# A gated product moved from VectorE to ScalarE and GpSimd, in a two-layer recurrent kernel

### Which function is being tuned?

```python
def _L0_ffn_ref(x, w1_w, w1_s, w2_w, w2_s, h1_w, h1_s, h2_w, h2_s, w3_w, w3_s):
    h = jax.nn.silu(_tlin(x, w1_w, w1_s)) * _tlin(x, w2_w, w2_s)      # z
    h = jax.nn.gelu(_tlin(h, h1_w, h1_s), approximate=False)
    h = jax.nn.gelu(_tlin(h, h2_w, h2_s), approximate=False)
    return _tlin(h, w3_w, w3_s)
...
def step(h, inp):                                                    # layer 1, 16 states per feature
    xc_t, B_t, C_t = inp
    h = A_discrete[None] * h + xc_t[:, :, None] * B_t[:, None, :]
    y = jnp.einsum('bn,bdn->bd', C_t, h) + D_param * xc_t
    return (h, y)
...
x = x + s0 * silu(_L0_ffn_ref(xn, ...))                              # layer 0, s0 from retention
x = x + s1 * silu(_L1_ffn_ref(xn, ...))                              # layer 1, s1 from the scan
```

### What does the change do?

The VectorE operation that read z2 from PSUM, scaled it and multiplied it into `plain` is gone. ScalarE copies z2 with its scale from PSUM to a new buffer `z_lin` (one buffer), and GpSimd multiplies it into `plain`; the PSUM bank is released by the copy, and the copy of the next slot waits for the multiply. GpSimd executes the multiply at the start of slots 0 to 3, ahead of `low_hidden` and `weigh_states`. The buffer is paid for by three comparison buffers in place of four and one `tie` tile in place of two.

```diff
--- before.py
+++ after.py
@@ -70,7 +70,7 @@
 NPLAIN = 3
 NHS = 3
 NPR = 4
-NBEATS = 4
+NBEATS = 3
 NYNT = 3
 
 
@@ -202,6 +202,7 @@
         sc = sb("sc", [P, CH, P])
         g0 = sc[:].rearrange("p c i -> p (c i)")
         mem = sb("mem", [P, CH, P])
+        z_lin = sb("z_lin", [P, HALF])
         plain = sb("plain", [P, NPLAIN, HALF])
         hidAh = sb("hidAh", [P, KT, HALF], F32R)
         hidAl = sb("hidAl", [P, KT, HALF], F32R)
@@ -222,7 +223,7 @@
         ssm = sb("ssm", [P, TAPS - 1 + SEQ])
         srow = sb("srow", [P, SEQ])
         scol = sb("scol", [P, CH])
-        tie = sb("tie", [P, 2, P])
+        tie = sb("tie", [P, P])
         beats = sb("beats", [P, NBEATS, HALF], BF16)
         fh = sb("fh", [P, KT, HALF])
         xc = sb("xc", [P, SEQ])
@@ -278,6 +279,7 @@
         xn_low = sem("xn_low")
         qg_ready = sem("qg_ready")
         mem_step = sem("mem_step")
+        z_ready = sem("z_ready")
         z_high = sem("z_high")
         hidden_low = sem("hidden_low")
         x1_ready = sem("x1_ready")
@@ -434,6 +436,13 @@
                 pool.tensor_tensor(v(qg), v(q), grow[:].rearrange("p (o i) -> p o i", o=1).broadcast_to([P, CPH, P]),
                                    ALU.mult).then_inc(qg_ready, 1)
 
+            def z_product(t, m):
+                k = HIDDEN.index(("z", t, m))
+                pool.wait_ge(l0_act_done, done(L0_ACT, ("z1", t, m)))
+                pool.wait_ge(l0_dve_done, done(L0_DVE, ("z2", t, m)))
+                pool.tensor_tensor(plain[:, k % NPLAIN, :], plain[:, k % NPLAIN, :],
+                                   z_lin[:], ALU.mult).then_inc(z_ready, 1)
+
             def low_hidden(kind, t, m):
 
                 k = HIDDEN.index((kind, t, m))
@@ -468,6 +477,8 @@
                 if n is not None and k == 3:
                     rstd_l1(n)
                 if v is not None:
+                    if k < KT:
+                        z_product(v, k)
                     if 1 <= k < 1 + KT:
                         low_hidden("z", v, k - 1)
                     elif 5 <= k < 5 + KT:
@@ -536,10 +547,14 @@
                 plain_free(k)
                 bank = full0(("z1", t, m))
                 act.activation(plain[:, k % NPLAIN, :], bank[:], ACT.Silu, scale=scale("w1_s", m)).then_inc(l0_act_done, 1)
+                act.wait_ge(l0_dve_full, done(L0_DVE, ("z2", t, m)))
+                if t * KT + m > 0:
+                    act.wait_ge(z_ready, t * KT + m)
+                act.activation(z_lin[:], bank0d[:], ACT.Copy, scale=scale("w2_s", m)).then_inc(l0_dve_done, 1)
 
             def z_round(t, m):
                 k = HIDDEN.index(("z", t, m))
-                act.wait_ge(l0_dve_done, done(L0_DVE, ("z2", t, m)))
+                act.wait_ge(z_ready, t * KT + m + 1)
                 act.activation(pair["z", t % 2][0][:, m, :], plain[:, k % NPLAIN, :], ACT.Copy).then_inc(z_high, 1)
 
             def gate_l0(t):
@@ -1034,13 +1049,6 @@
                                                     ALU.mult, ALU.add)
                     last.then_inc(l0_dve_done if (j, c) == steps[-1] else mem_step, 1)
 
-            def z_product(t, m):
-                k = HIDDEN.index(("z", t, m))
-                full0(("z2", t, m))
-                dve.wait_ge(l0_act_done, done(L0_ACT, ("z1", t, m)))
-                dve.scalar_tensor_tensor(plain[:, k % NPLAIN, :], bank0d[:], scale("w2_s", m), plain[:, k % NPLAIN, :],
-                                         ALU.mult, ALU.mult).then_inc(l0_dve_done, 1)
-
             def residual_l0(t):
                 full0(("s", t))
                 dve.wait_ge(l0_act_done, done(L0_ACT, ("w3", t)))
@@ -1103,16 +1111,16 @@
                 if not 0 <= j < CPH:
                     dve.tensor_scalar(bt, row, s_i, None, ALU.is_le if j < 0 else ALU.is_lt).then_inc(beats_ready, 1)
                     return
-                if r >= 2:
-                    dve.wait_ge(beats_ready, r - 1)
-                dve.scalar_tensor_tensor(tie[:, c % 2, :], row[:, ck(j)], s_i, tri[:],
+                if r >= 1:
+                    dve.wait_ge(beats_ready, r)
+                dve.scalar_tensor_tensor(tie[:], row[:, ck(j)], s_i, tri[:],
                                          ALU.is_equal, ALU.mult).then_inc(tie_ready, 1)
                 if j > 0:
                     dve.tensor_scalar(bt[:, 0:j * P], row[:, 0:j * P], s_i, None, ALU.is_lt)
                 if j < CPH - 1:
                     dve.tensor_scalar(bt[:, (j + 1) * P:], row[:, (j + 1) * P:], s_i, None, ALU.is_le)
                 dve.wait_ge(tie_ready, u // 2 * CH + c + 1)
-                dve.scalar_tensor_tensor(bt[:, ck(j)], row[:, ck(j)], s_i, tie[:, c % 2, :],
+                dve.scalar_tensor_tensor(bt[:, ck(j)], row[:, ck(j)], s_i, tie[:],
                                          ALU.is_lt, ALU.add).then_inc(beats_ready, 1)
 
             def token_weights(t):
@@ -1183,8 +1191,6 @@
                     gate_y(last)
                 if last is not None and last != UNITS - 1 and k == 2:
                     mod_update(last)
-                if v is not None and k < KT:
-                    z_product(v, k)
                 if last is not None and k == 5:
                     output(last)
                 if n is not None and 8 <= k < 10:
```

### What does the profiler show before the change?

The page is one execution under the profiler, slowest core; times in us unless marked ns, Lnnn a source line. Parts: engine busy times, 40 slices in busy tenths (PEclk is TensorE's granted clock), DMA queues, the critical chain, the costliest instruction groups (busy, mean ns, idle before and its releaser), DMA issues.

```text
span 659.2 us, 6095 instructions
## 1 busy us (share of the span) xinstructions
PE 530.5 (80%) x1795; PEld 311.9 (47%) x1795; DVE 487.5 (74%) x751; ACT 323.8 (49%) x546; POOL 353.9 (54%) x316
## 2 busy tenths in 40 slices
PE   1358887798988998798898988889889888777774
PEld 0235655465645664465455654656456433323331
DVE  2520230477889898977968998878699969998965
ACT  3336586567644655376535843566545632432110
POOL 1724453388438673755647764684376635433333
PEclk9998998999998999998999999899999988879969
DMA  8200000000000000000000000000000000000000
GB/s 327 84 2 0 18 0 1 16 0 1 0 17 0 33 0 16 2 32 1 16 1 30 3 0 0 9 25 0 0 1 16 1 0 0 16 1 0 16 0 16
DMA packets 5505, 11.63 MB, mean 18 GB/s; under 512 B 736, under 2 KB 1504, under 8 KB 5216
## 3 DMA queue, kind: packets, MB, share of 16 engines
q1 hardware_dynamic: 4464, 9.47, 4.0%
q10 hardware_dynamic: 1008, 1.77, 0.8%
HBM read 9.13 MB, written 2.10 MB: 17 GB/s over the span
## 4 chain that ended last, share of the span: by engine, by line
PE 40%; DVE 29%; issue 14%; ACT 11%; POOL 3%; DMA 1%; DVEq 0%; SPq 0%; POOLq 0%; ACTq 0%
PE bank0a L796 13%; PE ybank L902 6%; DVE hs L1151 6%; DVE xbank L1138 6%; PE bank1a L878 4%; PE bank1a L852 3%; DVE plain L1041 2%; ACT plain L530 2%; PE xbank L894 2%; DMA Bt<-w_in 1%; ACT L518 1%; DVE beats L1115 1%; PE bank0a L754 1%; POOL hidAl L445 1%; DVE beats L1113 1%
## 5 line engine op out<-in xcount | busy, mean ns | idle before, releaser
L457 POOL TENSOR_TENSOR pr<-hs,Ct 128x512 f32<-128x512 f32 x128 | 174.1, 1361 | 145.7 <-DVE hs L1151 134.2
L902 PE MATMUL ybank<-pr,gat 128*128 128x512 f32 x256 | 136.9, 618 | 5.7 <-POOL pr L457 5.7
L894 PE MATMUL xbank<-xpair,spr 128*128 128x512 f32 x128 | 97.3, 760 | 17.0 <-DVE hs L1151 16.9
L1138 DVE TENSOR_TENSOR xbank<-xbank,Bt 128x512 f32<-128x512 f32 x128 | 88.2, 689 | 28.9 <-PE xbank L894 28.7
L445 POOL TENSOR_TENSOR hidAl<-plain,hidAh 128x512 fp32r<-128x512 f32 x48 | 63.1, 1316 | 62.2 <-ACT hidAh L531 52.3
L445 POOL TENSOR_TENSOR hidBl<-plain,hidBh 128x512 fp32r<-128x512 f32 x48 | 62.6, 1307 | 48.9 <-ACT hidBh L531 45.7
L1151 DVE TENSOR_TENSOR_SCAN hs<-decay,carry,xbank 128x512 f32<-128x512 f32 x64 | 81.7, 1277 | 7.4 <-DVE xbank L1138 0.5
L1151 DVE TENSOR_TENSOR_SCAN hs<-decay,xbank 128x512 f32<-128x512 f32 x64 | 77.8, 1215 | 6.3
L902 PEld LDWEIGHTS ybank<-pr,gat 128*128 128x128 f32 x256 | 48.0, 196 | 40.3 <-issue 20.9
L796 PE MATMUL bank0a<-hidAh,hTh 128*128 128x512 f32 x128 | 56.7, 443 | 8.4 <-ACT hidBh L531 7.2
L796 PE MATMUL bank0a<-hidBh,hTh 128*128 128x512 f32 x128 | 58.0, 453 | 1.8 <-ACT hidAh L531 1.6
(11 more groups left out here) (150 smaller groups left out, 1035.6 us busy)
## 6 DMA issues: line engine op xcount, KB each, us to landing
xt<-x_tok SPq DMA_DIRECT2D x8, 256.0 KB, 2.8
xr<-x_feat SPq DMA_DIRECT2D x8, 256.0 KB, 8.1
out<-xr SPq DMA_DIRECT2D x8, 256.0 KB, 2.0
fh<-h_w SPq DMA_DIRECT2D x1, 1024.0 KB, 11.2
pr<-h_w SPq DMA_DIRECT2D x1, 1024.0 KB, 13.8
lw<-l_w ACTq DMA_DIRECT2D x1, 640.0 KB, 7.2
g<-spread ACTq DMA_DIRECT2D x1, 512.0 KB, 6.3
Bt<-w_in SPq DMA_DIRECT2D x1, 512.0 KB, 9.0
```

Of the source, the lines that this page charges most:

```text
L457: pool.tensor_tensor(pr[:, i % NPR, :], hs[:, i % NHS, :], Ct[:, hs_(u)], ALU.mult).then_inc(p_ready, 1)
L894: pe.matmul(xbank[i % 2][:], spr[:, at, :], xpair[:, half, hs_(u)], start=True, stop=True).then_inc(xs_full, 1)
L902: pe.matmul(ybank[:], gat[:, P - DPG * (k + 1):2 * P - DPG * (k + 1)], pr[:, i % NPR, :], start=(k == 0), stop=(k == NGRP - 1)).then_inc(y ...
L1138: dve.tensor_tensor(xbank[i % 2][:], xbank[i % 2][:], Bt[:, hs_(u)], ALU.mult).then_inc(xb_ready, 1)
```

### How fast was the old version?

| | |
|---|---|
| time, median of 3 runs (lowest to highest) | 659.96 us (655.25 to 660.21) |
| profiled execution: its own time | 660.97 us |
| profiled execution: span | 659.2 us |
| mean granted TensorE clock | 0.954 |
| TensorE (matmul) busy | 530.5 us, 80% |
| VectorE busy | 487.5 us, 74% |
| GpSimd busy | 353.9 us, 54% |
| ScalarE busy | 323.8 us, 49% |
| chain that ended last, by engine | PE 40%, DVE 29%, issue 14%, ACT 11%, POOL 3% |

### What happened to the run time?

Change in run time: +4.8%.

The kernel after took 689.37 us (median of 4 runs, 687.74 to 692.66), beside 657.61 us (4 runs, 655.07 to 660.21) for the kernel before on the same chip. The ratio is 1.0479, with a 95% interval of 1.0441 to 1.0517: 31.8 us slower. The profiled execution took 690.1 us, with a span of 688.3 us (before: 659.2 us).

What follows compares the result with a forecast made beforehand. The prediction took VectorE to pace slots 0 to 3 and TensorE from slot 4, with GpSimd nearly critical too. About 15 us, twice 1 to 3 us, and 0 to 2 us either way were summed as 660 + 17 = 677 us, range 660 to 693.

Steps and rivals of the forecast that it cites:

- GpSimd has about 1.3 us of room in a stretch of 15.4 us, so the fourth low part comes 2.6 us later in each of six periods: GpSimd, slots 0 to 3: three added multiplies, 3.9 us less 1.3 us idle, delay h1; six scanning periods cost about 15 us.
- VectorE's gain ends in a wait: VectorE, slots 0 to 3 of scanning periods: the time freed there is not gained, since TensorE sets the pace afterwards.
- the 17.7 us that were freed: VectorE, periods with a scan: z products removed, 6 x 4 x 0.74 us, out of 23.5 us in all.
- Smaller buffers and an earlier release of the PSUM bank are worth 0 to 2 us: Fewer comparison buffers and the PSUM bank released earlier: 0 to 2 us either way.
- The two periods without a scan cost 1 to 3 us each: Path to h1 without a scan: a 0.74 us step becomes a copy and 1.3 us multiply, about 1 to 3 us each.
- Behind the fourth low part TensorE sets the pace and little is given back: TensorE, from h1 in slot 4 of scanning periods: it sets the pace, so little of the 2.6 us delay is recovered.

### Why was the prediction right in the main and short by 12 us?

The main cause of the 31.8 us is GpSimd's time. In each period (the time in which one unit of 512 tokens is scanned and another goes through layer 0) the change puts four multiplies of 1.27 us into GpSimd's list in the very slots in which that list was full. They stand ahead of the low parts, the subtractions for which TensorE's next product, h1, waits. With the multiply alone put back on VectorE the kernel took 664.6 us instead of 689.4 us, and with the subtractions moved to VectorE in its place 662.6 us, so the loss needs GpSimd's load. With 32 extra multiplies on GpSimd that nothing waits for, and the z product untouched, the kernel before with smaller buffers rose from 658.5 to 674.3 us, so GpSimd's load alone makes half of it; the rest appears only with the z product itself in GpSimd's list.

- *GpSimd has about 1.3 us of room in a stretch of 15.4 us, so the fourth low part comes 2.6 us later in each of six periods.* Right for GpSimd: in the two traces the last low part falls back by 16.5 us over the six periods, 2.75 us each. That h1 comes later by as much was too simple: six of the eight matmuls of the first h1 product run before the fourth low part lands, and the last of the eight fell back by 12.0 us in all. The page of the Trainium skill "GPSIMD Engine Reference", section "Engine selection", says that a two-input elementwise operation belongs on VectorE, since GpSimd is about twice as slow at it. The trace agrees: 1288 ns on GpSimd for the multiply, 736 ns on VectorE for the operation that it replaced, 1.75 times as long.
- *VectorE's gain ends in a wait.* Right: its idle time until TensorE had delivered rose from 28.9 to 45.1 us before the multiply ahead of the scan, and from 3.2 to 28.9 us before an operation of the output, whose product stands behind h1 in TensorE's list. These waits hold the 17.7 us that were freed and the delay itself; the trace does not part the two.
- *Smaller buffers and an earlier release of the PSUM bank are worth 0 to 2 us.* For the buffers this was right: alone they gave a ratio of 1.0001 (0.9978 to 1.0024). The release was not tried by itself.
- *The two periods without a scan cost 1 to 3 us each.* Too small: the first scan came 7.9 us later, 4 us for each. The forecast gave the longer step, a copy and a multiply in place of 0.74 us, as the reason, but not that it comes round with every product. ScalarE rounds a product before it takes the next silu and the next copy, so multiply, rounding, silu and copy form one serial loop for every product. The timeline of the first period after shows a turn of it (start us, us, instruction):

```profile
46.19 1.27 POOL L443 TENSOR_TENSOR plain<-plain,z_lin 128x512 f32<-128x512 f32 x1 [0.41 <-ACT z_lin L553]
...
47.42 1.28 POOL L454 TENSOR_TENSOR hidAl<-plain,hidAh 128x512 fp32r<-128x512 f32 x1
47.50 0.63 ACT L558 ACTIVATE hidAh<-plain 128x512 fp32r<-128x512 f32 x1 [1.45 <-POOL plain L443]
48.03 0.67 ACT L549 ACTIVATE plain<-bank0a,col 128x512 f32<-128x512 f32 x1
48.60 0.68 ACT L553 ACTIVATE z_lin<-bank0d,col 128x512 f32<-128x512 f32 x1
49.42 1.27 POOL L443 TENSOR_TENSOR plain<-plain,z_lin 128x512 f32<-128x512 f32 x1 [0.72 <-ACT z_lin L553]
```

  A turn takes 49.42 - 46.19 = 3.23 us; before, the products of this period came 2.12 us apart. The low parts then queue behind the multiplies as well: with them moved to VectorE, the first scan came 3.7 us later and not 7.9.
- *Behind the fourth low part TensorE sets the pace and little is given back.* The step that failed most. Nothing was given back, and 5.8 us more were lost there; with the extra multiplies alone 1.8 us were given back, and with the smaller buffers alone, which cost no time, the trace shows 1.7 us lost, so some of the 5.8 us may be chance. The sum held the matmuls at the speed that the trace of before showed, but TensorE, left waiting at the start of h1, was granted half of its clock in part of what followed: in the six periods 37.5 us at 1.2 GHz instead of 23.9 us, about 7 us of time by an estimate (half of the difference). In one period of the kernel after, h1 was starved (TensorE busy 2.47 of 5.90 us), and in the 5.7 us behind it the granted clock was 0.50; in the next period it was starved as well (1.85 of 5.30 us), and the clock stayed at 1.00. "TensorE: Matmul & The Clock Gate" in the Trainium skill, section "HAM oscillation — how this bites in real kernels", tells of the like: a TensorE that waits for a DMA between bursts of matmuls is throttled again, and half of the throttled time is lost. The trace agrees in the first of these two starts of h1 and not in the second.

Added up: 7.9 us before the first scan, about 15 us of GpSimd occupancy and about 7 us of clock in the six periods, less 1.0 us in the last two, are 29 us, the difference of the spans (688.3 - 659.2). The forecast of 677 us had the occupancy about right at 15.6 us, partly by luck, as the first h1 product fell back by less and the rest of h1 by more, and was short on the other two terms. Its own terms (15 us, twice 1 to 3 us, and 2 us either way) have their middle at 19 us and not at the 17 us that it gave. The result lies inside its range of 660 to 693 us, near the upper end.

What stays open: what decides whether a starved start of h1 is followed by a stretch at half clock. No run forced the clock up or down by itself, so its 7 us are read from the traces, not shown by an experiment, and so is the split between clock and occupancy. Nor did a run measure the longer route of a product (a copy, one shared buffer, a multiply) without other load: with the multiply back on VectorE the kernel was still 6.2 us slower than before, and how much of that is the route is not shown.

### What carries over to other kernels?

Before work is moved to an engine with a low busy share, read its timeline in the slots where the work will stand: GpSimd was busy 54% of the span, but 13.9 of 15.5 us in the slots that got the multiplies. GpSimd's list is executed in order, so an added operation delays everything behind it; ask which operation behind it another engine waits for. And where a starved TensorE sets the pace afterwards, look at its granted clock as well as at the wait: here 13.6 us more of the six periods were at half clock.

### What did the runs show of the hardware?

When the multiply was put back on VectorE, with both operands in SBUF, it took anything from 0.66 to 1.76 us, depending on what GpSimd did. Three rows of that kernel's timeline, and the row of its tile (min/median/max ns):

```profile
273.70 1.77 POOL L447 TENSOR_TENSOR hidAl<-plain,hidAh 128x512 fp32r<-128x512 f32 x1
274.26 1.76 DVE L1047 TENSOR_TENSOR plain<-plain,z_lin 128x512 f32<-128x512 f32 x1
...
280.83 0.68 DVE L1047 TENSOR_TENSOR plain<-plain,z_lin 128x512 f32<-128x512 f32 x1
```

```profile
L1047 DVE TENSOR_TENSOR plain<-plain,z_lin x32: 656/692/1759, 42.6 to 496.0; 128x512 f32<-128x512 f32 x32
```

The slow one began in the middle of a GpSimd subtraction and ended 0.55 us after it. So it is with all seven of the 32 that took over 0.9 us: each began inside a running GpSimd subtraction or product of 128x512 and ended 0.55 us after it. Where VectorE's multiply began 0.04 to 0.26 us ahead of a GpSimd product, it took no longer, and the product took 1.56 to 1.82 us in place of some 1.28 us (eleven cases). "SBUF — State Buffer" in the Trainium skill, section "SBUF: two separate sides", says that VectorE operations with two SBUF inputs and GpSimd share a port pair that one of them holds while the other waits; both groups of cases agree with that. The old z product, which read one operand from PSUM, was the steadier one: 719 to 752 ns in all 32.
